# Edge network of a four-layer graph kernel: index loads moved to a DMA queue, half of the weighting moved to VectorE, pairs of instructions merged, and more buffers in a later stage

## The chip, the cores and the metric

The kernel runs on 1 core of one Trainium2 chip. The metric is the time of one execution in microseconds (us), lower is better. The engines are called as the profile calls them: PE (TensorE, with PEld for its weight loads), DVE (VectorE), ACT (ScalarE), POOL (GpSimd) and SP (SyncE, here a DMA queue only).

## What is computed

Four graph layers on 6250 nodes of 128 features and 206250 edges, sorted by target node. Two stages are touched by the change; the others are left as they were.

```python
h = jnp.maximum(_layernorm(x, axis=-1), 0.0)
x = x + _L0_gnn_ref(h, edge_index, edge_weight, ...)      # the edge network
...
def _L0_gnn_ref(x, edge_index, edge_attr, w1, b1, g1, be1, w2, b2, g2, be2):
    ef = jnp.concatenate([x[source], x[target]], axis=1)
    h = jax.nn.leaky_relu(layer_norm(ef @ w1 + b1, g1, be1), SLOPE)
    h = jax.nn.leaky_relu(layer_norm(h @ w2 + b2, g2, be2), SLOPE)
    h = h * edge_attr[:, None]
    return jax.ops.segment_sum(h, target, num_segments=N)
...
# in _L2_gnn_ref, the attention layer
    weighted = alpha_mean[:, None] * h_proj[col]
    h_prime = segment_sum(weighted, row, num_segments=num_nodes)
```

## The kernel before

**Edge network** (`edge_mlp`, L989). Edges are worked through in 202 units of S = 8 rows of 128 edges; a unit has two halves q of G = 4 rows. Each engine has its own queue and works strictly in order; they meet at semaphores. `skewed` (L878) writes out for each engine one iteration k after another, in which each stage works on unit k minus its lag, in the order in which the stages are listed. For unit u:

- POOL, `gathers` (L1039): eight indirect DMAs fetch the source rows (`ga`, two buffers p), by indices in the tile `stage`.
- ACT, `indices` (L1130), lag -2: copies the eight index columns into `stage`, after `u_ready` says that PE has used the buffer of unit u - 2. In ACT's queue this stands behind the four `root` groups of the iteration.
- PE, `layer1` (L1194), lag 0: waits for the eight gathers and puts them into `psU` (L1200), then adds the target's part with one-hot matrices (L1202) for each *visit* of a 128-node tile, and ends with L1206 (`u_ready`). A unit has one visit, or two where it straddles a tile boundary.
- DVE, `lookup.vector` (L346), lag 0: the one-hot matrices of the targets for `layer1`, in one buffer.
- ACT, `root1`, `root2` (L1147, L1151), lags 0 and 1: the squared sums of a half (L1138) and the square root (L1144), for either normalisation; the listed order is root1 q0, root2 q0, root1 q1, root2 q1.
- DVE, `normal1` (L1081), lag 1: waits for both roots, a reciprocal (L1083), then the product y for each half (L1089).
- PE, `turn` (L1184), lag 1: eight transposes into `psT` (L1191). ACT, `affine1` (L1155), lag 1: scale and shift, one instruction for each half (L1161). DVE, `leaky1` (L1092), lag 1: one instruction for each half (L1097). PE, `layer2` (L1209), lag 1.
- DVE, `normal2` (L1100, products L1106) and `message` (L1111; L1113, L1118), lag 2.
- ACT, `weigh` (L1164), lag 2: eight instructions (L1171) multiply the messages by the edges' weights, into one of two buffers, after `unit_done` says that this buffer's sums are done.
- DVE, `scatter.vector` (L414, L404), lag 3: one-hot matrices for the sums, and the sum of the visit before. PE, `sums` (L449), lag 3: the sums of a visit.

The orders of the queues in an iteration are so: PE turn(k-1), layer1(k), layer2(k-1), sums(k-3). DVE normal1(k-1), lookup(k), normal2(k-2), leaky1(k-1), message(k-2), scatter(k-3). ACT affine1(k-1), the four root groups, indices(k+2), weigh(k-2).

**Attention sum** (`stream_sum`, L762). 101 units of S = 16 rows come from HBM in order, four buffers ahead. ACT, `scaling` (L789), multiplies each row by its weight into `scaled`, which has two buffers; for unit u it waits until PE has begun unit u - 1 (`unit_done`, counted at L439). PE sums a unit's visits (L449), DVE makes the one-hot matrices (L414).

Of the kernel before, what the change touches and what calls it, by code (L numbers as in the profile page):

```python
# [15 lines left out]
P = 128  # L16
# [745 lines left out]
def stream_sum(nc, z, table, keyF, weightF, out, sorted_edges, S):  # L762
# [5 lines left out]
    with ExitStack() as ctx:  # L768
        m = Mem(nc, ctx, "sum_attention")
        data = m.sb("values", [P, R, S, C])  # L770
        scaled = m.sb("values_scaled", [P, 2, S, C])
        landed = [m.sem(f"landed{b}") for b in range(R)]
# [3 lines left out]
        with nc.Block() as block:  # L776
            @block.sync
            def _(sp):
                def load(u, b):
                    if not (isinstance(u, int) and u < R):  # L780
                        sp.wait_ge(scaled_ready, u * S - (R - 1) * S)
                        sp.sem_inc(waited, 1)
                    rows = sorted_edges[bass.ds(u * (S * P), S * P), 0:C]
                    sp.dma_start(data[:, b, :, :], rows.rearrange("(j p) f -> p j f", p=P)).then_inc(landed[b], 16)
                in_rounds(sp, load, NS, R)

            @block.scalar
            def _(act):
                def scaling(u, b):  # L789
                    act.wait_ge(landed[b], (u - b) * (16 // R) + 16)  # L790
                    if not peeled(u):
                        act.wait_ge(scatter.unit_done, 2 * u)
                    for j in range(S):
                        act.activation(scaled[:, b % 2, j, :], data[:, b, j, :], ACT.Copy,  # L794
                                       scale=weightF[:, bass.ds(u * S + j, 1)]).then_inc(scaled_ready, 1)
# [193 lines left out]
def edge_mlp(nc, z, tabA, table, w2, b2, g1, be1, g2, be2):  # L989
# [4 lines left out]
    with ExitStack() as ctx:  # L994
        m = Mem(nc, ctx, "mlp")
        ga = m.sb("ga", [P, 2, S, C])
        stage = m.sb("index_stage", [P, 2, S], I32)
        staged, waited = m.sem("staged"), m.sem("waited")
        y = m.sb("y", [P, 2, G, C])
# [28 lines left out]
        var2, std2, r2, y2_ready, y3_ready = (m.sem(s) for s in ("var2_ready", "std2_ready", "r2_ready", "y2_ready", "y3_ready"))  # L1028
        weighted_each = m.sem("weighted_each")
        out_ready, weighted_ready, cleared = m.sem("out_ready"), m.sem("weighted_ready"), m.sem("cleared")  # L1030
# [3 lines left out]
        with nc.Block() as block:  # L1034
            @block.gpsimd
            def _(pool):
                pool.memset(z.SUM[:], 0.0).then_inc(cleared, 1)

                def gathers(u, p):  # L1039
                    pool.wait_ge(staged, u + 1)  # L1040
                    pool.sem_inc(waited, 1)
# [7 lines left out]
            def _(sp):  # L1049
# [5 lines left out]
                sp.dma_start(rowsb[:, 2, :], b2.partition_broadcast(P)).then_inc(w_in, 16)  # L1055
                pairs(z, sp, lambda u, p: lookup.sync(sp, u, p, u_ready, 2), NS)

            @block.vector
            def _(dve):
# [21 lines left out]
                def normal1(u, p):  # L1081
                    dve.wait_ge(std1, u * 2 + 2)
# [9 lines left out]
                def leaky1(u, p, q):  # L1092
                    g = u * 2 + q
                    dve.wait_ge(v_ready, g + 1)
                    if not opening(u):
                        dve.wait_ge(h_ready, g - 1)
                    dve.scalar_tensor_tensor(out=zT[:, q, :, :], in0=vT[:, q, :, :], scalar=SLOPE, in1=vT[:, q, :, :],  # L1097
                                             op0=ALU.mult, op1=ALU.max).then_inc(z_ready, 1)

                def normal2(u, p):  # L1100
                    dve.wait_ge(std2, u * 2 + 2)
                    dve.reciprocal(rstd[:, :, 1, :], std[:, :, 1, :]).then_inc(r2, 1)
# [8 lines left out]
                def message(u, p):  # L1111
# [4 lines left out]
                    if not opening(u):  # L1116
                        dve.wait_ge(weighted_ready, u * 2)
                    dve.scalar_tensor_tensor(out=out[:], in0=y3[:], scalar=SLOPE, in1=y3[:], op0=ALU.mult, op1=ALU.max  # L1118
                                             ).then_inc(out_ready, 1)

                dve.wait_ge(cleared, 1)
                scatter.start_vector(dve)
                skewed(dve, NS, (normal1, 1), (lambda u, p: lookup.vector(dve, u, p), 0),
                       (normal2, 2), (lambda u, p: leaky1(u, p, 0), 1), (lambda u, p: leaky1(u, p, 1), 1), (message, 2),
                       (lambda u, p: scatter.vector(dve, u * S, u * 4), 3))
                scatter.finish_vector(dve)

            @block.scalar
            def _(act):
                def indices(u, p):  # L1130
                    if not peeled(u):
                        act.wait_ge(u_ready, u * 2 - 2)
                    act.activation(stage[:, p, :], z.srcI[:, bass.ds(u * S, S)], ACT.Copy).then_inc(staged, 1)

                def root(u, q, layer, squares, var_sem, std_sem, used):
                    g = u * 2 + q
# [18 lines left out]
                def affine1(u, p):  # L1155
                    for q in range(2):
                        g = u * 2 + q
                        act.wait_ge(t_ready, g + 1)
                        if not opening(u):
                            act.wait_ge(z_ready, g - 1)  # L1160
                        act.activation(vT[:, q, :, :], psT[:, q, :].rearrange("p (j e) -> p j e", j=G), ACT.Identity,  # L1161
                                       bias=cols[:, 1:2], scale=cols[:, 0:1]).then_inc(v_ready, 1)

                def weigh(u, p):  # L1164
                    if not peeled(u):
                        act.wait_ge(scatter.unit_done, u * 2)
                    for q in range(2):
                        g = u * 2 + q
                        act.wait_ge(out_ready, u + 1)
                        for j in range(G):  # L1170
                            act.activation(weighted[:, p, q * G + j, :], out[:, q, j, :], ACT.Copy,  # L1171
                                           scale=z.one_w[:, bass.ds(g * G + j, 1), 1]).then_inc(weighted_each, 1)
                        act.wait_ge(weighted_each, g * G + G)
                        act.sem_inc(weighted_ready, 1)

                act.wait_ge(w_in, 6 * 16)
                indices(0, 0)
                indices(1, 1)
                skewed(act, NS, (affine1, 1), (lambda u, p: root1(u, p, 0), 0), (lambda u, p: root2(u, p, 0), 1),
                       (lambda u, p: root1(u, p, 1), 0), (lambda u, p: root2(u, p, 1), 1), (indices, -2), (weigh, 2))  # L1180

            @block.tensor
            def _(pe):
                def turn(u, p):  # L1184
                    for q in range(2):
                        g = u * 2 + q
                        pe.wait_ge(y_ready, g + 1)
                        if not opening(u):
                            pe.wait_ge(v_ready, g - 1)
                        for j in range(G):  # L1190
# [31 lines left out]
                def sums(u, p):  # L1222
                    scatter.tensor(pe, u * S, u * 4, lambda j: weighted[:, p, j, :],
                                   lambda j: pe.wait_ge(weighted_each, u * S + (j + 1)))
                pe.wait_ge(w_ready, 2)
# [1091 lines left out]
```

## Time and profile before

| | us |
|---|---|
| median of 3 runs | 13155.57 (13146.71 to 13156.12) |
| profiled execution | 13166.32 |
| its span | 13164.7 |
| edge network, first gather to last sum | about 140 to 2830 |
| attention sum | about 10379 to 11025 |

How to read it: of each engine the profile gives the instructions with start and duration, the idle time before each, and what ended that idle time. "issue" as a releaser means that the engine's own sequencer was not yet there. A group's mean is that of one instruction; where several run in line, each starts a little before the one ahead has ended, so that the step from start to start is shorter than the duration. An engine that is 70 to 80% busy in a stage can still set its pace, if its idle time is a part of its own loop.

### The profile page before, as it was taken

How to read it: one execution, taken by the hardware profiler on the slowest of the kernel's cores; microseconds unless marked ns; L12 is line 12 of the kernel's file. 1: busy time of each engine (PE TensorE's matmuls, PEld its weight loads, DVE VectorE, ACT ScalarE, POOL GpSimd, SP SyncE). 2: the span in 40 equal slices, each digit the busy share in tenths (PEclk: the TensorE clock that was granted, in tenths of full speed). 3: DMA queues.
4: the chain of work that ended last, by engine and by line, in shares of the span. 5: the costliest groups of instructions: out<-in, count | busy, mean ns of one | idle time of the engine just before them, and what ended most of it. 6: DMA issues, size and time to landing. Idle time of an engine off the chain costs nothing. (4 is left out here: it accounts for less than half of the span.)

```text
span 13164.7 us, 249756 instructions
## 1 busy us (share of the span) xinstructions
PE 7438.5 (57%) x53283; PEld 6638.2 (50%) x53485; DVE 6467.4 (49%) x18807; ACT 5700.8 (43%) x20909; POOL 8045.2 (61%) x8159
## 2 busy tenths in 40 slices
PE   5787777854444444444445985555552486444443
PEld 4666666644444444443335874444441386333343
DVE  6788787875555452222224883333334775222222
ACT  4777777753333330000004985555552375222222
POOL 4666676657777776777774006777773002777776
PEclk8999999976666666666667996777765798666666
DMA  2222222222222222222223223333338363222212
GB/s 68 59 61 60 58 61 59 60 60 77 78 77 78 76 75 58 52 52 51 52 52 62 75 72 102 104 102 103 101 103 67 93 167 97 52 52 52 52 52 57
DMA packets 911960, 950.69 MB, mean 72 GB/s; under 512 B 389311, under 2 KB 650396, under 8 KB 911772
## 3 DMA queue, kind: packets, MB, share of 16 engines
q0 software_dynamic: 260160, 534.29, 15.2%
q1 hardware_dynamic: 651740, 415.73, 13.0%
q8 instruction: 21, 0.34, 0.0%
q14 instruction: 39, 0.32, 0.0%
HBM read 813.62 MB, written 135.81 MB: 72 GB/s over the span
## 5 line engine op out<-in xcount | busy, mean ns | idle before, releaser
L656 POOL DMA_INDIRECT sum_sage_rows<-tabH,sum_sage_index_stage x3232 | 3059.2, 947 | 1172.0 <-issue 1005.3
L449 PE MATMUL sum_sage_acc<-sum_sage_rows,sum_sage_onehot 128*128 128x130 f32 (+1 forms) x8000 | 1725.1, 405 | 2097.6 <-DMA sum_sage_rows<-tabH,sum_sage_index_stage 2066.6
L449 PEld LDWEIGHTS sum_sage_acc<-sum_sage_rows,sum_sage_onehot 128*128 128x128 f32 x8000 | 1617.9, 310 | 2181.6 <-issue 2173.9
L1043 POOL DMA_INDIRECT mlp_ga<-tabA,mlp_index_stage x1616 | 1794.2, 1110 | 848.0 <-issue 478.5
L656 POOL DMA_INDIRECT sum_gcn_rows<-tabX,sum_gcn_index_stage x1616 | 1536.0, 951 | 1222.7 <-SPq L640 704.5
L414 DVE SCALAR_TENSOR_TENSOR sum_sage_onehot<-kept_dstF,kept_tile_base,sum_sage_iota_row 128x512 f32<-128x512 f32 x1000 | 734.7, 747 | 2488.3 <-PE sum_sage_acc L449 2436.8
L1823 POOL DMA_INDIRECT sorted_edges<-sort_record,sort_rank x1616 | 1575.4, 975 | 584.4 <-issue 486.8
L449 PE MATMUL sum_gcn_acc<-sum_gcn_rows_scaled,sum_gcn_onehot 128*128 128x128 f32 x4000 | 854.9, 403 | 1208.2 <-ACT sum_gcn_rows_scaled L678 1207.6
L449 PEld LDWEIGHTS sum_gcn_acc<-sum_gcn_rows_scaled,sum_gcn_onehot 128*128 128x128 f32 x4000 | 801.1, 307 | 1262.1 <-issue 1257.8
L414 DVE SCALAR_TENSOR_TENSOR sum_gcn_onehot<-kept_dstF,kept_tile_base,sum_gcn_iota_row 128x512 f32<-128x512 f32 x500 | 369.5, 747 | 1623.3 <-PE sum_gcn_acc L449 1621.4
L678 ACT ACTIVATE sum_gcn_rows_scaled<-sum_gcn_rows,kept_one_w 128x128 f32<-128x128 f32 x1616 | 494.1, 388 | 1500.9 <-DMA sum_gcn_rows<-tabX,sum_gcn_index_stage 1500.9
L671 ACT ACTIVATE sum_sage_index_stage<-kept_srcI 128x8 int32 (+1 forms) x404 | 81.0, 201 | 1511.8 <-PEq L439 1511.8
L1988 PE MATMUL sort_psV<-sort_value_query_parts,sort_target_onehot 128*128 x6000 | 633.2, 292 | 172.8 <-DVE sort_target_onehot L346 171.5
L1988 PEld LDWEIGHTS sort_psV<-sort_value_query_parts,sort_target_onehot 128*128 128x128 bf16 x6000 | 576.5, 134 | 266.7 <-issue 257.6
L449 PE MATMUL mlp_acc<-mlp_msg_weighted,mlp_onehot 128*128 128x128 f32 x4000 | 555.6, 297 | 269.7 <-DVE mlp_onehot L414 268.9
L449 PEld LDWEIGHTS mlp_acc<-mlp_msg_weighted,mlp_onehot 128*128 128x128 f32 x4000 | 510.9, 207 | 309.6 <-issue 308.3
L1138 ACT ACTIVATE mlp_squares<-mlp_psU 128x128 f32<-128x128 f32 x1616 | 421.4, 274 | 490.1 <-PE mlp_psU L1206 485.6
L794 ACT ACTIVATE _attention_values_scaled<-sum_attention_values,by_source_weightF 128x128 f32<-128x128 f32 x1616 | 477.6, 388 | 308.7 <-PEq L439 157.5
L449 PE MATMUL sum_attention_acc<-_attention_values_scaled,sum_attention_onehot 128*128 128x128 f32 x4768 | 561.5, 278 | 83.0 <-ACT _attention_values_scaled L794 71.0
L1764 PE MATMUL query_sums_acc<-query_sums_prod,query_sums_low_onehot 128*128 128x196 f32 x3232 | 586.7, 335 | 20.0 <-ACT query_sums_low_onehot L1735 18.5
L449 PEld LDWEIGHTS sum_attention_acc<-_attention_values_scaled,sum_attention_onehot 128*128 128x128 f32 x4768 | 542.8, 193 | 101.8 <-issue 101.8
L1979 PE MATMUL sort_psG<-sort_next_place_parts,sort_lowT 128*128 128x49 f16 x3232 | 208.6, 197 | 673.4 <-DVE sort_picked L1895 496.9
(409 smaller groups left out, 16763.8 us busy)
## 6 DMA issues: line engine op xcount, KB each, us to landing
sum_attention_values<-sorted_edges SPq DMA_DIRECT2D x101, 1024.0 KB
mlp_target_rows<-dst_row SPq DMA_DIRECT2D x202, 256.0 KB
sum_sage_source_rows<-src_row SPq DMA_DIRECT2D x202, 256.0 KB
sum_sage_rows<-tabH,sum_sage_index_stage POOLq DMA_INDIRECT x3232
query_sums_target_rows<-dst_row SPq DMA_DIRECT2D x202, 256.0 KB
sort_target_rows<-dst_row SPq DMA_DIRECT2D x202, 256.0 KB
sort_low_rows<-src_low_row SPq DMA_DIRECT2D x202, 256.0 KB
mlp_ga<-tabA,mlp_index_stage POOLq DMA_INDIRECT x1616
```

The source lines that it names most:

```text
L414: dve.scalar_tensor_tensor(out=self.onehot[:, h * G:h * G + G, :], in0=bcast(self.keyF[:, bass.ds(first + h * G, G)], P), scalar=self.z.ti ...
L449: pe.matmul(self.acc[:, bank, 0:self.width], self.onehot[:, j, :], row(j), start=j == 0, stop=j == S - 1).then_inc(self.product_done, 1)
L656: pool.indirect_dma_start(data[:, q, j, 0:C], None, source, bass.IndirectOffsetOnAxis(ap=stage[:, q, j:j + 1], axis=0),).then_inc(landed[q ...
L671: act.activation(stage[:, q, :], index[:, bass.ds(g * S, S)], ACT.Copy).then_inc(staged, 1)
L678: act.activation(scaled[:, q, j, :], data[:, q, j, :], ACT.Copy, scale=scale[:, bass.ds(g * S + j, 1)]).then_inc(scaled_ready, 1)
L794: act.activation(scaled[:, b % 2, j, :], data[:, b, j, :], ACT.Copy, scale=weightF[:, bass.ds(u * S + j, 1)]).then_inc(scaled_ready, 1)
L1043: pool.indirect_dma_start(ga[:, p, j, :], None, tabA, bass.IndirectOffsetOnAxis(ap=stage[:, p, j:j + 1], axis=0),).then_inc(landed[p], 16)
L1138: ins = act.activation(junk[:, layer, j, :], squares[:, q, j, :], ACT.Square, accum_out=var[:, q, layer, j:j + 1])
L1764: ins = pe.matmul(acc[:], low[:, p, j, :], prod[:, p, j, :], start=False, stop=False)
L1823: pool.indirect_dma_start(sorted_edges, bass.IndirectOffsetOnAxis(ap=rank[:, p, j:j + 1], axis=0), record[:, p, j, :], None).then_inc(scat ...
L1979: ins = pe.matmul(psG[:, q, j, 0:A], lowT[:, p, e, :], place_parts[:, p, i, :], start=i == 0, stop=e == 0 and i == 1)
L1988: return pe.matmul(psV[:, e // 2, e % 2 * W:e % 2 * W + W], onehot, parts[:, bass.ds(tile, 1), i, :].rearrange("p a f -> p (a f)"), start= ...
```

## The change

In the edge network:

- The index columns come by DMA from SP's queue (`indices`, now ahead of the target rows' DMA in SP's loop), after the same `u_ready`; POOL waits for the DMA's semaphore.
- `weigh` on ACT makes the first four rows of a unit alone; the last four are one DVE instruction over 128 x 512 (`weigh_half`), listed last in DVE's iteration, which waits for `unit_done` and for the message.
- `normal1`, `affine1` and `leaky1` make both halves in one instruction (128 x 1024); the square root is taken once for both halves, after the second half's squares.

In the attention sum `scaled` has four buffers; ACT may be four units ahead of PE, and PE's loop is written out over four units.

```diff
@@ stream_sum
-        scaled = m.sb("values_scaled", [P, 2, S, C])
+        scaled = m.sb("values_scaled", [P, R, S, C])
-                    if not peeled(u):
-                        act.wait_ge(scatter.unit_done, 2 * u)
+                    if not (isinstance(u, int) and u < R):
+                        act.wait_ge(scatter.unit_done, 2 * u - 2 * (R - 2))
...
-                in_rounds(pe, products, NS, 2)
+                in_rounds(pe, products, NS, R)
@@ edge_mlp
-                    pool.wait_ge(staged, u + 1)
+                    pool.wait_ge(staged[p], parity_count(u, p))
...
-                pairs(z, sp, lambda u, p: lookup.sync(sp, u, p, u_ready, 2), NS)
+                def indices(u, p):
+                    if not peeled(u):
+                        sp.wait_ge(u_ready, u * 2 - 2)
+                        sp.sem_inc(indexed, 1)
+                    sp.dma_start(stage[:, p, :], z.srcI[:, bass.ds(u * S, S)]).then_inc(staged[p], 16)
+                def lists(u, p):
+                    indices(u, p)
+                    lookup.sync(sp, u, p, u_ready, 2)
+                pairs(z, sp, lists, NS)
...
-                    for q in range(2):
-                        g = u * 2 + q
-                        if not opening(u):
-                            dve.wait_ge(t_ready, g - 1)
-                        dve.tensor_tensor(y[:, q, :, :], psU[:, q, :].rearrange("p (j f) -> p j f", j=G),
-                                          bcast(rstd[:, q, 0, :], C), ALU.mult).then_inc(y_ready, 1)
+                    if not opening(u):
+                        dve.wait_ge(t_ready, u * 2)
+                    dve.tensor_tensor(y[:], psU[:].rearrange("p q (j f) -> p q j f", j=G),
+                                      rstd[:, :, 0, :].unsqueeze(3).to_broadcast([P, 2, G, C]), ALU.mult
+                                      ).then_inc(y_ready, 2)
+                def leaky1(u, p):
+                    dve.wait_ge(v_ready, u + 1)
+                    if not opening(u):
+                        dve.wait_ge(h_ready, u * 2)
+                    dve.scalar_tensor_tensor(out=zT[:], in0=vT[:], scalar=SLOPE, in1=vT[:], op0=ALU.mult, op1=ALU.max
+                                             ).then_inc(z_ready, 2)
...
+                def weigh_half(u, p):
+                    if not peeled(u):
+                        dve.wait_ge(scatter.unit_done, u * 2)
+                    dve.wait_ge(out_ready, u + 1)
+                    dve.tensor_tensor(weighted[:, p, G:S, :], out[:, 1, :, :],
+                                      bcast(z.one_w[:, bass.ds(u * S + G, G), 1], C), ALU.mult).then_inc(weighted_half, 1)
...
-                       (normal2, 2), (lambda u, p: leaky1(u, p, 0), 1), (lambda u, p: leaky1(u, p, 1), 1), (message, 2),
-                       (lambda u, p: scatter.vector(dve, u * S, u * 4), 3))
+                       (normal2, 2), (leaky1, 1), (message, 2),
+                       (lambda u, p: scatter.vector(dve, u * S, u * 4), 3), (weigh_half, 2))
...
-                    act.wait_ge(var_sem, g + 1)
+                    if q == 0:
+                        return
+                    act.wait_ge(var_sem, u * 2 + 2)
-                    act.activation(std[:, q, layer, :], var[:, q, layer, :], ACT.Sqrt, bias=z.eps[:], scale=1.0 / C
+                    act.activation(std[:, :, layer, :], var[:, :, layer, :], ACT.Sqrt, bias=z.eps[:], scale=1.0 / C
...
+                    act.activation(vT[:].rearrange("p q j e -> p (q j e)"), psT[:].rearrange("p q e -> p (q e)"),
+                                   ACT.Identity, bias=cols[:, 1:2], scale=cols[:, 0:1]).then_inc(v_ready, 1)
...
+                    for j in range(G):
+                        act.activation(weighted[:, p, j, :], out[:, 0, j, :], ACT.Copy,
+                                       scale=z.one_w[:, bass.ds(u * S + j, 1), 1]).then_inc(weighted_each, 1)
```

DVE's queue at the end of one iteration of the edge network and the start of the next, of before and then of the change: the one-hot matrices of the sums, the sum itself, and the reciprocal and product of normal1 (L1083 and L1089 before, L1093 and L1097 now).

```order
L414 SCALAR_TENSOR_TENSOR mlp_onehot<-kept_dstF,kept_tile_base,kept_iota_row 128x512
L418 ISA
L404 ISA
L404 REGISTER_ALU
L404 TENSOR_TENSOR first_SUM<-first_SUM,mlp_acc 128x128
L421 ISA
L410 COMPARE_AND_BRANCH
L891 UNCONDITIONAL_BRANCH
L891 ISA
L1083 RECIPROCAL mlp_rstd<-mlp_std 128x2x4
L1088 REGISTER_ALU
L1089 TENSOR_TENSOR mlp_y<-mlp_psU,mlp_rstd 128x512 x2
```

```order
L404 TENSOR_TENSOR first_SUM<-first_SUM,mlp_acc 128x128
L421 ISA
L410 COMPARE_AND_BRANCH
L1134 TENSOR_TENSOR mlp_msg_weighted<-mlp_msg,kept_one_w 128x512
L891 UNCONDITIONAL_BRANCH
L891 ISA
L1093 RECIPROCAL mlp_rstd<-mlp_std 128x2x4
L1096 ISA
L1097 TENSOR_TENSOR mlp_y<-mlp_psU,mlp_rstd 128x1024
```

One instruction, L1134, now stands between the sum and the next unit's reciprocal, and the two products of normal1 are one.

SP's queue in the edge network's loop, of before and then of the change: the DMAs of the target rows (L335) and, new, of the indices (L1061).

```order
L284 UNCONDITIONAL_BRANCH
L284 ISA
L335 ISA
L335 DMA mlp_target_rows<-dst_row 128x1024
L333 REGISTER_ALU
L335 ISA
L335 DMA mlp_target_rows<-dst_row 128x1024
```

```order
L284 UNCONDITIONAL_BRANCH
L284 ISA
L1061 ISA
L1061 DMA mlp_index_stage<-kept_srcI 128x8
L333 ISA
L335 ISA
L335 DMA mlp_target_rows<-dst_row 128x1024
L1059 ISA
L1061 ISA
L1061 DMA mlp_index_stage<-kept_srcI 128x8
L335 ISA
L335 DMA mlp_target_rows<-dst_row 128x1024
```

Each unit's index DMA stands ahead of that unit's target rows, in a queue that does nothing else.

## Rows read from the trace of the kernel before

**Rows 1.** Windows, edge network: stretch, length, busy us (instructions) of PE, PEld, DVE, ACT, POOL; clock.

```profile
140.00:2830.00 2690.00, 2101.89 (x14265) 1787.43 (x14466) 2131.48 (x4523) 1937.33 (x9519) 1794.23 (x1616) 0.94 0.22 59
```

**Rows 2.** Groups by line, DVE, 400 to 2600 us: busy, mean ns | idle before, releasers.

```profile
L414 DVE SCALAR_TENSOR_TENSOR mlp_onehot<-kept_dstF,kept_tile_base,kept_iota_row 128x512 f32<-128x512 f32 x418 | 298.1, 751 | 127.2 <-issue 65.1 <-PE mlp_acc L449 62.2
...
L1118 DVE SCALAR_TENSOR_TENSOR mlp_msg<-mlp_y 128x1024 f32<-128x1024 f32 x168 | 205.8, 1225 | 5.7
```

**Rows 3.** Waits, 400 to 2600 us: who waited for whom, us in total, times, longest.

```profile
POOL mlp_ga L1043 <- ACT mlp_index_stage L1133: 309.0, 113, 7.7
...
DVE mlp_target_onehot L346 <- PE mlp_psU L1202: 111.7, 68, 8.2
PE mlp_psU L1200 <- DMA mlp_ga<-tabA,mlp_index_stage: 103.9, 60, 4.0
...
DVE mlp_rstd L1083 <- ACT mlp_std L1144: 87.6, 47, 5.1
...
DVE mlp_onehot L414 <- PE mlp_acc L449: 62.2, 54, 4.2
...
DVE mlp_zT L1097 <- ACT mlp_vT L1161: 16.5, 50, 0.5
```

**Rows 4.** Timeline, DVE, one iteration with single visits: start, us, instruction [idle before].

```profile
1505.10 0.20 DVE L1083 RECIPROCAL mlp_rstd<-mlp_std 128x8 f32<-128x8 f32 x1
1505.42 1.29 DVE L1089 TENSOR_TENSOR mlp_y<-mlp_psU,mlp_rstd 128x512 f32<-128x512 f32 x2
1506.99 0.88 DVE L346 TENSOR_SCALAR mlp_target_onehot<-mlp_target_rows,kept_node_col 128x512 f32<-128x512 int16 x2 [0.28 <-issue]
...
1510.10 1.28 DVE L1097 SCALAR_TENSOR_TENSOR mlp_zT<-mlp_vT 128x512 f32<-128x512 f32 x2
1511.30 1.22 DVE L1113 TENSOR_TENSOR mlp_y<-mlp_y,mlp_rowsb 128x1024 f32<-128x1024 f32 x1
...
1514.10 1.41 DVE L414 SCALAR_TENSOR_TENSOR mlp_onehot<-kept_dstF,kept_tile_base,kept_iota_row 128x512 f32<-128x512 f32 x2 [0.32 <-issue]
...
1515.62 0.20 DVE L1083 RECIPROCAL mlp_rstd<-mlp_std 128x8 f32<-128x8 f32 x1
```

**Rows 5.** Timeline, DVE and PE, around units with two visits.

```profile
1489.08 1.47 DVE L414 SCALAR_TENSOR_TENSOR mlp_onehot<-kept_dstF,kept_tile_base,kept_iota_row 128x512 f32<-128x512 f32 x2 [0.84 <-PE mlp_acc L449]
...
1492.02 1.18 PE L1191 MATMUL mlp_psT<-kept_ident,mlp_y 128*128 128x128 f32 x8
...
1496.03 1.19 DVE L346 TENSOR_SCALAR mlp_target_onehot<-mlp_target_rows,kept_node_col 128x512 f32<-128x512 int16 x2 [2.26 <-PE mlp_psU L1202]
```

**Rows 6.** Timelines of PE, ACT and DVE, the way of one late gather.

```profile
1498.74 0.19 PE L1206 MATMUL mlp_psU<-kept_zero_wide,kept_zero 128*128 128x4 bf16 x2
...
1505.60 0.20 ACT L1133 ACTIVATE mlp_index_stage<-kept_srcI 128x8 int32 x1
...
1520.76 3.75 PE L1200 MATMUL mlp_psU<-mlp_ga,kept_ident 128*128 128x512 f32 x4 [2.79 <-DMA mlp_ga<-tabA,mlp_index_stage]
...
1531.79 0.20 DVE L1083 RECIPROCAL mlp_rstd<-mlp_std 128x8 f32<-128x8 f32 x1 [5.09 <-ACT mlp_std L1144]
```

**Rows 7.** Timeline at the edge network's start, SP and DVE: a small DMA and who waits for it.

```profile
135.56 0.43 SPq L1055 DMA_DIRECT2D mlp_rowsb<-in_L_gnn_b_dram  x1
...
140.37 0.29 DVE L1062 TENSOR_REDUCE mlp_w_mean<-mlp_w 128x1 f32<-128x128 f32 x1 [9.93 <-DMA mlp_rowsb<-in_L_gnn_b_dram]
```

**Rows 8.** The gathers: their group on the page, and two of the timeline of POOL.

```profile
L1043 POOL DMA_INDIRECT mlp_ga<-tabA,mlp_index_stage x1616 | 1794.2, 1110 | 848.0 <-issue 478.5 <-ACT mlp_index_stage L1133 369.5
...
1507.90 0.95 POOL L1043 DMA_INDIRECT mlp_ga<-tabA,mlp_index_stage  x1 [0.30 <-issue]
...
1510.41 2.93 POOL L1043 DMA_INDIRECT mlp_ga<-tabA,mlp_index_stage  x1 [0.30 <-issue]
```

**Rows 9.** Waits, attention sum, 10400 to 11000 us.

```profile
ACT _attention_values_scaled L794 <- PEq L439: 149.8, 46, 3.3
...
PE sum_attention_acc L449 <- ACT _attention_values_scaled L794: 67.3, 91, 0.8
```

More of the change, by code:

```diff
@@ L790, in scaling @@
                     act.wait_ge(landed[b], (u - b) * (16 // R) + 16)
-                    if not peeled(u):
-                        act.wait_ge(scatter.unit_done, 2 * u)
+                    if not (isinstance(u, int) and u < R):
+                        act.wait_ge(scatter.unit_done, 2 * u - 2 * (R - 2))
                     for j in range(S):
-                        act.activation(scaled[:, b % 2, j, :], data[:, b, j, :], ACT.Copy,
+                        act.activation(scaled[:, b, j, :], data[:, b, j, :], ACT.Copy,
                                        scale=weightF[:, bass.ds(u * S + j, 1)]).then_inc(scaled_ready, 1)
@@ L997, in edge_mlp @@
         stage = m.sb("index_stage", [P, 2, S], I32)
-        staged, waited = m.sem("staged"), m.sem("waited")
+        staged, waited, indexed = [m.sem(f"staged{p}") for p in range(2)], m.sem("waited"), m.sem("indexed")
         y = m.sb("y", [P, 2, G, C])
@@ L1081, in normal1 @@
                 def normal1(u, p):
[L1082 removed]
+                    dve.wait_ge(std1, u + 1)
                     dve.reciprocal(rstd[:, :, 0, :], std[:, :, 0, :]).then_inc(r1, 1)
                     dve.wait_ge(r1, u + 1)
[L1085 to L1098 removed]
+                    if not opening(u):
+                        dve.wait_ge(t_ready, u * 2)
[8 more added lines that the diff above has]
+                                             ).then_inc(z_ready, 2)
                 def normal2(u, p):
[L1101 removed]
+                    dve.wait_ge(std2, u + 1)
                     dve.reciprocal(rstd[:, :, 1, :], std[:, :, 1, :]).then_inc(r2, 1)
@@ L1129, in _ @@
             def _(act):
[L1130 to L1133, printed above, removed]
                 def root(u, q, layer, squares, var_sem, std_sem, used):
-                    g = u * 2 + q
+                    if q == 1 or not opening(u):
+                        act.wait_ge(var_sem, u * 2 + q)
                     for j in range(G):
@@ L1155, in affine1 @@
                 def affine1(u, p):
[L1156 to L1162, printed above, removed]
+                    act.wait_ge(t_ready, u * 2 + 2)
+                    if not opening(u):
+                        act.wait_ge(z_ready, u * 2)
+                    act.activation(vT[:].rearrange("p q j e -> p (q j e)"), psT[:].rearrange("p q e -> p (q e)"),
+                                   ACT.Identity, bias=cols[:, 1:2], scale=cols[:, 0:1]).then_inc(v_ready, 1)
                 def weigh(u, p):
@@ L1166, in weigh @@
                         act.wait_ge(scatter.unit_done, u * 2)
[L1167 to L1174, printed above, removed]
+                    act.wait_ge(out_ready, u + 1)
+                    for j in range(G):
+                        act.activation(weighted[:, p, j, :], out[:, 0, j, :], ACT.Copy,
+                                       scale=z.one_w[:, bass.ds(u * S + j, 1), 1]).then_inc(weighted_each, 1)
+                    act.wait_ge(weighted_each, u * G + G)
+                    act.sem_inc(weighted_ready, 1)
                 act.wait_ge(w_in, 6 * 16)
-                indices(0, 0)
-                indices(1, 1)
                 skewed(act, NS, (affine1, 1), (lambda u, p: root1(u, p, 0), 0), (lambda u, p: root2(u, p, 0), 1),
-                       (lambda u, p: root1(u, p, 1), 0), (lambda u, p: root2(u, p, 1), 1), (indices, -2), (weigh, 2))
+                       (lambda u, p: root1(u, p, 1), 0), (lambda u, p: root2(u, p, 1), 1), (weigh, 2))
             @block.tensor
@@ L1188, in turn @@
                         if not opening(u):
-                            pe.wait_ge(v_ready, g - 1)
+                            pe.wait_ge(v_ready, u)
                         for j in range(G):
@@ L1222, in sums, with wait_row @@
                 def sums(u, p):
-                    scatter.tensor(pe, u * S, u * 4, lambda j: weighted[:, p, j, :],
-                                   lambda j: pe.wait_ge(weighted_each, u * S + (j + 1)))
+                    def wait_row(j):
+                        if j < G:
+                            pe.wait_ge(weighted_each, u * G + (j + 1))
+                        elif j == G:
+                            pe.wait_ge(weighted_half, u + 1)
+                    scatter.tensor(pe, u * S, u * 4, lambda j: weighted[:, p, j, :], wait_row)
                 pe.wait_ge(w_ready, 2)
```

5 lines of the change are left out of this document (3 added, 2 removed).

## Prediction

> **What bounds the kernel now.** The sum is made against the profiled execution, 13166.32 us; the median of the runs shown, 13155.57, lies 10.75 us below it, and what I find as a difference is taken off the median. The two stages of the change are read apart. First the windows give each engine's load in the edge network [rows 1]: of 2690 us DVE is busy 2131 (79%), PE 2102, ACT 1937, POOL 1794. No engine is full, so the next view is the groups by line, for counts, then the waits, where one looks for who is held up by whom. Between 400 and 2600 us there are 168 units (one message each), so 2200 / 168 = 13.10 us a unit, and 418 / 2 = 209 visits, so 41 of the 168 have two visits [rows 2]; over all 202 units that makes 49. DVE waited there 87.6 us for the square roots, 111.7 and 62.2 for PE, 16.5 for ACT's affine step [rows 3]: 278 us, or 1.65 of the 13.10 us. So DVE's own loop, with its issue gaps, is 11.45 us a unit.
>
> The timeline of DVE shows that loop bare: an iteration with single visits runs from reciprocal to reciprocal in 1515.62 - 1505.10 = 10.52 us, with no idle time but two issue gaps of 0.28 and 0.32 [rows 4]. Two visits add waits that belong to the work: 2.26 us where the second visit's target one-hot waits for PE to read the first, and 0.84 where the sums' one-hot does the same [rows 5]. They account for 41 x 2.26 = 93 of the 111.7 us and 41 x 0.84 = 34 of the 62.2. **DVE sets the pace most of the time**; what it loses besides is 87.6 + 16.5 + 28 + 19 = 151 us in 168 units, 181 in 202.
>
> Where does that loss come from? The rows of one late gather tell. PE ended a unit's layer1 at 1498.93; ACT wrote the indices two units on at 1505.60 to 1505.80, 6.9 us later, as four root groups stood ahead in its queue. The gathers so begun came so late that PE waited 2.79 us, then ran L1200 in 3.75 us, and DVE waited 5.09 us for the roots behind it [rows 6]. POOL waited for indices 113 times in 168 units, 309 us, PE for gathers 60 times, 104 us [rows 3].
>
> **The change, part by part.**
>
> *Indices by SP.* This removes 0.2 us from ACT, which doesn't matter, and the 6.9 us between layer1 and the indices. In its place comes a DMA. Its bounds: no sooner than its issue, 0.43 us; no later than the 4.8 us from the issue of the last of six small loads, at 135.56, to the start of DVE which waited for it, at 140.37 [rows 7]. The new DMA is the smaller and has the queue to itself apart from one load a unit, so I take the middle, 2.6 us. The gathers then start 6.9 - 2.6 = 4.3 us sooner (2.1 to 6.4 at the bounds), more than the 2.79 us by which PE was kept waiting. On SP's queue the target rows' DMA is moved behind the index DMA's issue, 0.43 us; it is fetched two units ahead, so that costs nothing unless DVE comes to wait for it, and then 0.43 us a unit at most, 87 us in all.
>
> *What this frees.* With gathers in time, DVE's wait for the roots (87.6 us) should go, and with ACT's shorter queue its wait for affine (16.5) and the rest of its wait for PE's sums (28); of the 19 us left of the lookup I take half. That is 141.6 us in 168 units, x 202 / 168 = **170 us gained**; the bounds are 85 (half of the sum) and 181 (all of it).
>
> *weigh_half on DVE.* 202 instructions of 128 x 512 on SBUF with a repeated operand. The nearest row is L1113, the same operation on twice the elements, 1.22 us, so 0.61; two one-hot instructions of this size take 1.41 in line, 0.70 each [rows 4]. I take 0.61. It stands where DVE's queue had no idle time, so it lies on the path whenever DVE sets the pace: 202 x 0.61 = **123 us lost**. If its offset and two waits are not run ahead of the sum's add, a gap like the 0.32 us ahead of L414 comes on top: (0.70 + 0.32) x 202 = 206 us, the upper bound. Its wait for `unit_done` asks that PE has begun the sums of unit k-3; PE begins them when the first one-hot L414 is there, just before, so I cost it at nothing. If PE is late, what is queued behind it is normal1, which needs roots of an even later PE step.
>
> *Merged pairs.* leaky1: two in line take 1.28 us, one instruction of twice the elements 1.22 as L1113: 202 x 0.06 = 12 us gained. normal1: nothing, since behind it L346 has an issue gap of 0.28 us while the sequencer loads the visit table; at most 0.07 x 202 = 14. But PE's eight transposes, which began 0.19 us after the first half of y, now wait for both: they ended at 1493.20, 0.72 us after y's end at 1492.48 [rows 4, 5], and would end 0.19 + 1.04 = 1.23 after it. Where DVE waits for layer1, in 49 units, this costs 49 x 0.5 = **25 us**; elsewhere PE has the time.
>
> *ACT.* It loses four weightings, two roots and the indices each unit. As it is 72% busy and not what DVE will wait for, nothing more is counted than the affine wait above.
>
> *POOL.* A gather takes 0.95 us, as the one at 1507.90; the one at 1510.41 took 2.93, begun while DVE ran leaky1 (1510.10 to 1511.38) and going on through L1113; the mean is 1.11 [rows 4, 8]. So gathers are drawn out while DVE runs instructions with two operands in SBUF. weigh_half is one more of these: of 5.1 us of such in an iteration (1.28 + 1.22 + 1.23 + 1.41) it makes 12% more, and the stretch is 8 x 0.16 = 1.3 us a unit, so 0.16 us. POOL's own need is (1794.2 + 478.5) / 202 = 11.25 us a unit, 11.4 then, below DVE's 12.9: off the path. The Trainium skill, "GPSIMD Engine Reference", section Specifications, says that GpSimd shares its SBUF interfaces with VectorE and contends with VectorE instructions that have two SBUF inputs; it speaks against moving work from ScalarE to such an instruction. By it alone every gather could meet one, which is the last rival below.
>
> *Attention sum.* PE waited 91 times for `scaled`, 67.3 us, 0.74 each and 0.8 at most; ACT waited 46 times for PE, 3.3 us at most [rows 9]. A true wait would vary, and ACT, which waits for PE in half of the units, is ahead. So the 0.74 us is PE's own gap between units, and more buffers only move where ACT waits: 0 us, at most 101 x 0.74 = 75 gained; nothing lost unless the longer loop costs issue time, under 0.1 us a unit or 10.
>
> **Sum:** -170 + 123 - 12 + 25 = **-34 us**: 13155.57 - 34 = 13122. A unit comes to 13.10 - 34 / 202 = 12.93 us. DVE is then full: its roots are late next.
>
> **Rivals.**
>
> *Forecast: late gathers go, DVE pays for weigh_half; 13122.* For it: DVE's iterations without idle time [rows 4], and the 4.3 us. Chance 0.46.
>
> *Same: three quarters of the gain.* Gathers of 2.93 us and units with two visits still make PE late now and then: -128 + 123 - 12 + 25 = +8, 13164. Against it: PE's waits are of 1.7 us on average, less than the 2.1 us won at worst. Chance 0.34.
>
> *Slower: the index DMA, L1061, lands too late.* If it takes as long as ACT's queue did, 6.9 us behind layer1, late gathers stay, with all of the 87.6 us for the roots; only 0.6 x (16.5 + 28) x 1.2 = 32 is won, and about 56 units (47 x 202 / 168) hide weigh_half in the wait, 34 us. Then -32 - 34 + 123 - 12 + 25 = +70, 13226. It decides from about 4.1 us on (6.9 - 2.79). For it: the 4.8 us; against it: six loads queued there. Chance 0.13.
>
> *Attention gains as meant:* 13122 - 75 = 13047. Against it, the equal 0.74 us. Chance 0.04.
>
> *POOL becomes the bound.* If the mean gather rose to 1.47 us, half of the 2.93, with 0.30 between two, that is 8 x 1.77 = 14.2 us a unit: 202 x (14.2 - 13.1) = +222, 13378. It decides when the mean gather passes 12.9 / 8 - 0.30 = 1.31 us. Chance 0.03.
>
> **Numbers.** A measurement of this kernel tells about 0.2%, 26 us, from no change. Faster by more: the forecast and the attention case, 0.50; within: 0.34; slower: 0.13 + 0.03 = 0.16. The range goes from 13070 (all 181 won and half of the attention's 75) to 13200 (weigh_half at 0.96 us with the forecast's gain, 13193, and half way into the slower case). The forecast's own range is 13097 (181 won, and 14 from normal1) to 13155 (155 won, and 0.70 us for weigh_half).
>
> **What would show it.** Right: waits of POOL for indices under 1 us a unit; DVE's wait for the roots below 20 us; L1134 at 0.6 to 0.75 us with no idle time ahead; a single-visit iteration of about 11.1 us; the attention sum still 646 us with the 0.74 us gaps. Wrong: DVE waiting at L1134 for PE, roots still waited for by the 80 us, gathers with a mean above 1.3 us, or a stage of attention much under 640 us.

## The result and the profile after

The changed kernel takes 13078.48 us, median of 3 runs (13073.15 to 13078.74), against 13155.57: a ratio of 0.9942 with a 95% interval of [0.992, 0.9965]. That is 77 us less, where 34 less was forecast. The time lies in the range that was given, 13070 to 13200, but below 13097 to 13155, the forecast's own. Taken again beside the experiments below, the kernel before had medians of 13145.45 (19 runs) and 13144.36 (20 runs), 10 and 11 us under the three runs here, so the gain is probably nearer 66 or 67 us than 77. The profiled span is 13076.8 us.

Nearly all of the difference lies in the edge network: from its first instruction to its last it takes 2611.6 us instead of 2680.5, 69 less, which fits the smaller figures. The attention sum takes 645.4 instead of 645.8. The two profiled spans differ by 88 us; nearly all of the other 19 lies in three gather-paced stages that the change leaves alone (two neighbour sums and a sort). A run that has these stages unchanged too, e4 below, shows the same 20 us in its profile and no gain in its time, so they vary from execution to execution and are no part of the explanation.

The same window as [rows 1]: stretch, length, busy us (instructions) of PE, PEld, DVE, ACT, POOL; clock. The stretch holds some 79 us of the next stage now, 9 before, so the sums are only a first look.

```profile
140.00:2830.00 2690.00, 2072.88 (x14529) 1748.43 (x14529) 2260.58 (x4464) 1522.21 (x8031) 1975.15 (x1640) 0.97 0.24 62
```

DVE went from 79% to 84%, ACT from 72% to 57%, POOL from 67% to 73%: work was moved onto the engine that set the pace, and the kernel is faster all the same. The groups of DVE between 400 and 2600 us show the moved work, L1134, at 0.685 us with next to no idle time ahead (0.4 us in 172 units); the prediction took 0.61:

```profile
L414 DVE SCALAR_TENSOR_TENSOR mlp_onehot<-kept_dstF,kept_tile_base,kept_iota_row 128x512 f32<-128x512 f32 x426 | 304.9, 752 | 83.6 <-issue 50.3 <-PE mlp_acc L449 33.0
L1097 DVE TENSOR_TENSOR mlp_y<-mlp_psU,mlp_rstd 128x1024 f32<-128x1024 f32 x173 | 211.9, 1225 | 34.9 <-DVE mlp_rstd L1093 34.9
...
L1134 DVE TENSOR_TENSOR mlp_msg_weighted<-mlp_msg,kept_one_w 128x512 f32<-128x512 f32 x172 | 117.9, 685 | 0.4
```

The waits of the same stretch (who waited for whom: us in total, times, longest) answer to [rows 3]:

```profile
POOL mlp_ga L1043 <- DMA mlp_index_stage<-kept_srcI: 141.9, 159, 3.5
...
DVE mlp_target_onehot L346 <- PE mlp_psU L1210: 123.6, 84, 2.8
...
DVE mlp_y L1097 <- DVE mlp_rstd L1093: 34.9, 173, 0.2
DVE mlp_onehot L414 <- PE mlp_acc L449: 33.0, 41, 0.8
...
PE mlp_psU L1208 <- DMA mlp_ga<-tabA,mlp_index_stage: 0.9, 2, 0.4
```

PE no longer waits for gathers (103.9 us before), DVE's 87.6 us for the square roots and 16.5 for affine have no row any more, and the wait of L414 for PE is down from 62.2 to 33.0, which is the part that the units with two visits carry. POOL waits for indices 0.83 us a unit instead of 1.84. One row is new: normal1, one instruction now, waits 0.20 us for the reciprocal just ahead of it on its own engine.

DVE's timeline, an iteration with single visits and, first, the wait of a second visit:

```profile
1504.67 0.52 DVE L346 TENSOR_SCALAR mlp_target_onehot<-mlp_target_rows,kept_node_col 128x512 f32<-128x512 int16 x1 [2.70 <-PE mlp_psU L1210]
...
1514.32 0.20 DVE L1093 RECIPROCAL mlp_rstd<-mlp_std 128x8 f32<-128x8 f32 x1
1514.71 1.23 DVE L1097 TENSOR_TENSOR mlp_y<-mlp_psU,mlp_rstd 128x1024 f32<-128x1024 f32 x1 [0.20 <-DVE mlp_rstd L1093]
1516.26 0.92 DVE L346 TENSOR_SCALAR mlp_target_onehot<-mlp_target_rows,kept_node_col 128x512 f32<-128x512 int16 x2 [0.32 <-issue]
...
1519.39 1.22 DVE L1105 SCALAR_TENSOR_TENSOR mlp_zT<-mlp_vT 128x1024 f32<-128x1024 f32 x1
1520.52 1.22 DVE L1121 TENSOR_TENSOR mlp_y<-mlp_y,mlp_rowsb 128x1024 f32<-128x1024 f32 x1
...
1524.62 0.28 DVE L404 TENSOR_TENSOR first_SUM<-first_SUM,mlp_acc  x1
1524.82 0.68 DVE L1134 TENSOR_TENSOR mlp_msg_weighted<-mlp_msg,kept_one_w 128x512 f32<-128x512 f32 x1
1525.42 0.19 DVE L1093 RECIPROCAL mlp_rstd<-mlp_std 128x8 f32<-128x8 f32 x1
```

From reciprocal to reciprocal it takes 11.10 us instead of 10.52 [rows 4]: a bare iteration is 0.58 us longer, L1134's 0.60 and the merged leaky1's and normal1's small change. The second visit's wait is 2.70 us instead of 2.26 [rows 5]. The mean unit, though, went from 13.1 to 12.8 us (172 units in 2200 us). So the gain is all in iterations that had waited.

The granted clock of TensorE rose too, and that is a part of the cause which the prediction left out. Of its two levels, 2.4 GHz (1.00 in the windows) and 1.2 (0.50), the windows of 400 to 2600 us show this mean, before and after (the last figure but two):

```profile
400.00:2600.00 2200.00, 1738.42 (x11880) 1481.71 (x12048) 1763.25 (x3731) 1606.80 (x7893) 1493.52 (x1343) 0.95 0.23 60
400.00:2600.00 2200.00, 1751.19 (x12339) 1477.95 (x12340) 1870.76 (x3649) 1263.95 (x6708) 1664.91 (x1378) 0.99 0.24 62
```

In [rows 6] PE stood idle 2.79 us for a late gather, and L1200 then took 3.75 us; the granted clock was 0.55 between 1520.76 and 1527.50. The timeline of PE before has the same work one unit earlier, at a granted clock of 1.00:

```profile
1507.28 1.88 PE L1200 MATMUL mlp_psU<-mlp_ga,kept_ident 128*128 128x512 f32 x4
1509.00 1.95 PE L1202 MATMUL mlp_psU<-first_H,mlp_target_onehot 128*128 x16
```

Behind the late gather L1202 took 3.19 us. So (3.75 - 1.88) + (3.19 - 1.95) = 3.1 of the 5.09 us that DVE then waited for the roots come from the lower clock, not from the lateness itself. The groups by line, 400 to 2600 us, before and after, show it for the whole stretch, in the mean of 657 ns against 593:

```profile
L1200 PE MATMUL mlp_psU<-mlp_ga,kept_ident 128*128 128x512 f32 x672 | 357.0, 657 | 104.0 <-DMA mlp_ga<-tabA,mlp_index_stage 103.9
L1208 PE MATMUL mlp_psU<-mlp_ga,kept_ident 128*128 128x512 f32 x688 | 323.9, 593 | 0.9 <-DMA mlp_ga<-tabA,mlp_index_stage 0.9
```

The way of one set of indices, on which the forecast was built [rows 6]. The timeline of PE, the end of a unit's layer1:

```profile
1507.29 0.19 PE L1214 MATMUL mlp_psU<-kept_zero_wide,kept_zero 128*128 128x4 bf16 x2
```

The timeline of SP's queue, the index DMA that this releases:

```profile
1507.73 0.52 SPq L1061 DMA_DIRECT2D mlp_index_stage<-kept_srcI  x1
```

The timeline of POOL, the first gather behind it, and two that the last section comes back to:

```profile
1510.21 1.04 POOL L1043 DMA_INDIRECT mlp_ga<-tabA,mlp_index_stage  x1 [2.77 <-DMA mlp_index_stage<-kept_srcI]
...
1518.48 0.94 POOL L1043 DMA_INDIRECT mlp_ga<-tabA,mlp_index_stage  x1 [0.30 <-issue]
1519.73 2.83 POOL L1043 DMA_INDIRECT mlp_ga<-tabA,mlp_index_stage  x1 [0.30 <-issue]
```

Layer1 ends at 1507.48 and the first gather starts 2.73 us later; with ACT the indices alone took 6.9 us. The forecast assumed 2.6 for the indices.

### The profile page after: what moved, and what is told of

It is laid out like the page before. It is cut to its first block and busy times, and to the rows that moved or that the text cites. A ratio compares the mean times of both kernels' runs of the same rounds, so it can differ in the third digit from the quotient of the medians.

```text
span 13076.8 us, 246608 instructions
## 1 busy us (share of the span) xinstructions
PE 7399.7 (57%) x53484; PEld 6588.9 (50%) x53485; DVE 6539.6 (50%) x18605; ACT 5249.9 (40%) x19293; POOL 8188.5 (63%) x8159
## 5 line engine op out<-in xcount | busy, mean ns | idle before, releaser
L1043 POOL DMA_INDIRECT mlp_ga<-tabA,mlp_index_stage x1616 | 1950.2, 1207 | 624.6 <-issue 463.7
L414 DVE SCALAR_TENSOR_TENSOR sum_sage_onehot<-kept_dstF,kept_tile_base,sum_sage_iota_row 128x512 f32<-128x512 f32 x1000 | 734.7, 747 | 2481.7 <-PE sum_sage_acc L449 2426.7
L414 DVE SCALAR_TENSOR_TENSOR sum_gcn_onehot<-kept_dstF,kept_tile_base,sum_gcn_iota_row 128x512 f32<-128x512 f32 x500 | 369.7, 747 | 1619.1 <-PE sum_gcn_acc L449 1617.2
L449 PE MATMUL mlp_acc<-mlp_msg_weighted,mlp_onehot 128*128 128x128 f32 x4000 | 517.3, 283 | 247.7 <-DVE mlp_onehot L414 246.8
L449 PEld LDWEIGHTS mlp_acc<-mlp_msg_weighted,mlp_onehot 128*128 128x128 f32 x4000 | 472.3, 194 | 292.0 <-issue 291.9
```

The costliest lines, as they stand in the source:

```text
L414: dve.scalar_tensor_tensor(out=self.onehot[:, h * G:h * G + G, :], in0=bcast(self.keyF[:, bass.ds(first + h * G, G)], P), scalar=self.z.ti ...
L449: pe.matmul(self.acc[:, bank, 0:self.width], self.onehot[:, j, :], row(j), start=j == 0, stop=j == S - 1).then_inc(self.product_done, 1)
L1043: pool.indirect_dma_start(ga[:, p, j, :], None, tabA, bass.IndirectOffsetOnAxis(ap=stage[:, p, j:j + 1], axis=0),).then_inc(landed[p], 16)
```

## Experiments

What is open is what each part of the change is worth. The theory: late gathers were DVE's loss, and weigh_half is a cost that lies on the path. The rivals: the gain comes from ACT's shorter queue, or weigh_half is free. Gains are against the kernel before as it was taken beside each run.

**e1: the change without `weigh_half`.** ACT weighs all eight rows, as before.

```diff
-                       (lambda u, p: scatter.vector(dve, u * S, u * 4), 3), (weigh_half, 2))
+                       (lambda u, p: scatter.vector(dve, u * S, u * 4), 3))
-                    for j in range(G):
+                    for q in range(2):
+                        for j in range(G):
```

> The changed kernel with one part undone: all eight rows are weighted on ACT again, the rest of the change stays. Theory (DVE sets the pace of the changed kernel; weigh_half's step of 0.60 us lies on its path): 202 x 0.60 = 121 us less, so about 12960, or up to 13000 if POOL's gathers (8 x (1.21 + 0.29) = 12.0 us a unit) come next; a unit falls from 12.80 to 12.2 to 12.4 us. Rival (the gain came from ACT's shorter queue, which brings the roots in time): with 1.3 us more on ACT the wait for the roots comes back, 13078 or above.

12979.72 us, 0.9871 [0.9855, 0.9888]: 166 us less than before. Without `weigh_half` the rest of the change is worth more than twice as much. Its price is the difference between this run and the change: 99 us between the medians, 100 between the two edge networks (2511.2 against 2611.6), and 89 if either gain is taken against its own before, of which the change's had three runs alone. ACT, with all eight weightings, still costs DVE next to nothing: DVE waits for the roots 2.9 us in 2000.

**e2: only the indices by SP**, all else as before.

```diff
-                       (lambda u, p: root2(u, p, 1), 1), (indices, -2), (weigh, 2))
+                       (lambda u, p: root2(u, p, 1), 1), (weigh, 2))
-                pairs(z, sp, lambda u, p: lookup.sync(sp, u, p, u_ready, 2), NS)
+                pairs(z, sp, lists, NS)
```

> The kernel before with one part of the change alone: the index columns come by DMA from SP's queue. Theory (late gathers were the loss): DVE's waits for the roots, 87.6 us in 400 to 2600, fall below 20 and the rest of its waits with them; 110 to 160 us less, 12995 to 13045, below the changed kernel. Rival (ACT's queue has to be shorter as well): under 50 us less, 13105 or above, roots still waited for.

13008.91 us, 0.9893 [0.9876, 0.9909], 137 less. Its waits, 400 to 2400 us (160 units):

```profile
DVE mlp_rstd L1093 <- ACT mlp_std L1149: 25.2, 23, 1.2
...
PE mlp_psU L1203 <- DMA mlp_ga<-tabA,mlp_index_stage: 0.3, 1, 0.3
```

PE waits for no gather, yet DVE still waits 25.2 us for the roots, where under 20 in a longer stretch was expected. ACT's queue is not what held them up: ahead of every one of these waits ACT had stood idle for layer1, for 1.9 to 2.6 us. Layer1 was late because PE ran at the lower clock. One such wait, from the timelines of PE, ACT and DVE:

```profile
489.56 2.05 PE L449 MATMUL mlp_acc<-mlp_msg_weighted,mlp_onehot 128*128 128x128 f32 x16 [0.45 <-DVE mlp_onehot L414]
...
504.02 3.10 PE L449 MATMUL mlp_acc<-mlp_msg_weighted,mlp_onehot 128*128 128x128 f32 x16 [1.96 <-DVE mlp_onehot L414]
...
512.15 0.28 ACT L1143 ACTIVATE mlp_squares<-mlp_psU 128x128 f32<-128x128 f32 x1 [2.54 <-PE mlp_psU L1209]
...
516.37 0.20 DVE L1093 RECIPROCAL mlp_rstd<-mlp_std 128x8 f32<-128x8 f32 x1 [1.13 <-ACT mlp_std L1149]
```

PE had waited 1.96 us for a one-hot; the granted clock was 0.50 from 505 to 507 us, and the sixteen products that took 2.05 us an iteration earlier took 3.10. With the transposes behind them (1.67 us instead of 1.17) that makes 1.55 us, more than the 1.13 that DVE then waited. Counted over 400 to 2600 us by what PE did in the 9 us up to layer1's end, all 25 waits for the roots in this run (27.1 us) follow a stretch at the lower level without a wait for a gather. Of the 88 us before, about 61 follow a late gather and the lower level together, 20 the lower level alone, 7 a late gather alone. So that wait had two causes, late gathers and PE's clock. The index DMA alone gives 137 of the 196 us that e5 reaches.

**e3: only `weigh_half`**, all else as before; `weigh` on ACT makes four rows.

```diff
-                       (lambda u, p: scatter.vector(dve, u * S, u * 4), 3))
+                       (lambda u, p: scatter.vector(dve, u * S, u * 4), 3), (weigh_half, 2))
```

> The kernel before with one part alone: the second half of the messages weighted on DVE in one instruction, nothing else. Theory (DVE's path grows by 0.6 us a unit except where it waits for the roots): 60 to 120 us more, 13215 to 13275. Rival (relief of ACT is what pays, its index copy comes 1.5 us sooner in the queue): 20 to 80 us less, 13075 to 13135.

13173.17 us, 1.0022 [1.0012, 1.0032], 28 more, under the 60 to 120 expected. Its waits, 400 to 2400 us (152 units), say why:

```profile
PE mlp_psU L1206 <- DMA mlp_ga<-tabA,mlp_index_stage: 127.6, 86, 3.4
...
DVE mlp_rstd L1083 <- ACT mlp_std L1152: 6.7, 3, 2.2
```

The wait for the roots fell from 87.6 us (2200 us) to 6.7, although PE waits for gathers more than before. The added instruction was paid for mostly out of a wait that DVE had anyway; what ACT's four fewer weightings add to that, no run separates. Together with e1: the same instruction costs about 28 us where DVE waits, and some 100 where the waits are gone.

**e4: only the four buffers** of the attention sum.

```diff
-        scaled = m.sb("values_scaled", [P, 2, S, C])
+        scaled = m.sb("values_scaled", [P, R, S, C])
```

> The kernel before with the attention sum's four buffers alone. Theory (the 0.74 us between units is PE's own): the stage stays at 645 to 647 us, the time within 15 us of 13156. Rival (those gaps are a wait for ACT): up to 75 us less, 13081.

13148.34 us, 1.000 [0.999, 1.0009]; the stage takes 645.3 us. Its wait, 10380 to 11015 us, is whole (0.74 each, as in [rows 9]):

```profile
PE sum_attention_acc L449 <- ACT _attention_values_scaled L794: 68.0, 92, 0.9
```

**e5: e1, with normal1's product in halves again**, to price the merged product by what it makes PE's transposes wait.

```diff
-                    dve.tensor_tensor(y[:], psU[:]...).then_inc(y_ready, 2)
+                    for q in range(2):
+                        dve.tensor_tensor(y[:, q, :, :], psU[:, q, :]...).then_inc(y_ready, 1)
```

> All eight rows weighted on ACT as in the run e1, and normal1's product made in two halves again; indices by SP, merged roots, affine and leaky1 stay. Theory (the merged product makes PE's transposes start later, DVE waits for that in the 49 units with two visits, about 0.4 us each; its reciprocal-to-lookup step is no shorter merged): 20 to 40 us below e1's 12980, so 12940 to 12960. Rival (one instruction in place of two is a gain, or POOL is the bound by now): 12980 or above.

12948.71 us, 0.9848 [0.9835, 0.9862]: 196 less than before, 31 less than e1 by the medians, and faster than both kernels of the case. The second visit's wait is 2.22 us again. The two intervals are each some 20 us wide to either side, so the 31 rests on the mechanism as well: of 201 iterations counted on DVE in either trace, the 48 with a second lookup visit shrank by 0.49 us each, from 14.61 to 14.12, the others by 0.03.

**e6: all eight rows weighted on DVE**, one instruction of 128 x 1024, none on ACT.

```diff
-                    dve.tensor_tensor(weighted[:, p, G:S, :], out[:, 1, :, :],
-                                      bcast(z.one_w[:, bass.ds(u * S + G, G), 1], C), ALU.mult).then_inc(weighted_half, 1)
+                    dve.tensor_tensor(weighted[:, p, :, :], out[:].rearrange("p q j f -> p (q j) f"),
+                                      bcast(z.one_w[:, bass.ds(u * S, S), 1], C), ALU.mult).then_inc(weighted_half, 1)
```

> The changed kernel with weigh_half doubled: all eight rows weighted on DVE in one instruction of 128 x 1024, none on ACT. Theory (DVE sets the pace): its step grows by 0.53 to 0.60 us, 107 to 121 us above the changed kernel's 13078, so 13185 to 13200; gathers are drawn out further, to a mean of 1.3 us. Rival (DVE has slack in the changed kernel): within 30 us of 13078.

13178.43 us, 1.0027 [1.0017, 1.0036]: 100 more than the change, a little under the 107 to 121 expected. With e1 this is a series: no row on DVE 12980, four 13078, eight 13178. The instruction takes 1219 ns now; the gathers' mean stayed at 1184 ns where 1.3 us was expected.

**e7: the change, with normal1's product in halves**, the edit of e5 made in the changed kernel itself.

> The changed kernel with normal1's product in two halves again, nothing else. Theory: 20 to 40 us below the changed kernel's 13078, 13038 to 13058; DVE's wait in the lookup of a second visit falls from 2.7 to 2.3 us. Rival: 13078 or above.

13067.62 us, 0.994 [0.9925, 0.9955], 11 us under the change and not to be told from it: a miss, 20 to 40 less had been expected. The second visit's wait did fall, to 2.27 us, but the gathers' mean rose to 1249 ns (page, costliest groups):

```profile
L1043 POOL DMA_INDIRECT mlp_ga<-tabA,mlp_index_stage x1616 | 2017.7, 1249 | 549.1 <-issue 510.0
```

POOL needs (2017.7 + 510.0) / 202 = 12.5 us a unit then, and waits for indices only 26.8 us in 157 units. It is nearly full, at a period of 12.7 (157 units in 2000 us). But that explains little of the miss: in these 2000 us PE waits for gathers 7.4 us in all, 0.9 at most, and DVE never for the roots. What did grow on DVE is the issue gap ahead of L414, from 45.5 us in the change to 56.6, in 157 units each. That is 0.07 us a unit, and the steps from the reciprocal through the lookup save 0.08, counted from start to start (0.11 in e5 against e1). Why the gap grew was not found.

**e8: `weigh_half` as four instructions with one operand in SBUF and a scalar.** Theory: gathers are longer because weigh_half reads two operands in SBUF.

```diff
-                    dve.tensor_tensor(weighted[:, p, G:S, :], out[:, 1, :, :], bcast(...), ALU.mult)...
+                    for j in range(G):
+                        ins = dve.tensor_scalar(weighted[:, p, G + j, :], out[:, 1, j, :],
+                                                z.one_w[:, bass.ds(u * S + G + j, 1), 1], None, ALU.mult)
```

> The changed kernel with weigh_half as four instructions of 128 x 128 with the weight as a scalar of each partition, so with one streamed operand. Theory (gathers are drawn out while DVE streams two operands from SBUF): the gathers' mean falls from 1.21 us towards the 1.08 us of the run e1; DVE's step grows from 0.60 to 0.8 to 1.04 us, so 13120 to 13170. Rival (any DVE instruction at this place does it): the mean stays at 1.2 us or above.

13138.52 us, 0.9995 [0.9985, 1.0004]. Four of 289 ns cost more than one of 685. The gathers' mean fell from 1207 to 1161 ns, a third of the way to e1's 1079, neither as the theory nor as the rival had it. The run can't decide on the operands, for a reason that stands in the last section.

## Why the prediction was right, and where its sizes were off

The medians form a chain: the kernel before (13144.36, 20 runs), e5, e1, the change.

| term | forecast | measured | from |
|---|---|---|---|
| waits that go, with leaky1 merged | -182 | -196 | e5 less before |
| normal1 merged, transposes later | +25 | +31 | e1 less e5 |
| weigh_half | +123 | +99 | the change less e1 |
| attention | 0 | 0 | e4 |
| sum | -34 | -66 | -77 against 13155.57 |

- *The number*, 13078, lies under the forecast's own range of 13097 to 13155. The range that was given reached down to 13070 for half of the attention's 75 us alone, and e4 shows that the attention gives nothing. That the time falls into it is luck so far; the signs of the other three terms are not.
- *The bound and its cause* held in the main: DVE sets the pace, most of its idle time began with late gathers, and gathers that start 2.7 us after layer1 take PE's wait from 103.9 us to 0.9. L1134 at 0.685 us without idle time, the iteration of 11.10 us, the waits for indices of 0.83 us and the attention sum all came as said.
- *What this frees*, 170 us, was laid to gathers in time and, for the smaller waits, to ACT's shorter queue. The step that failed is "With gathers in time, DVE's wait for the roots (87.6 us) should go". In e2 no gather is late, and 25.2 us in 160 units remain, behind stretches of PE at the lower clock, which no term of the sum has. With the pairs merged as well that wait is 2.9 us (e1) and 0.2 (e5), at a granted clock of 0.98 and 0.99 between 400 and 2600 us; it is 0.96 in e2. What the merges give as a whole, e5 less e2, is 60 us; the forecast counted 12 for leaky1 and, in the 170, the affine wait. About half of the 60 are these waits for the roots. Which of the merges keeps PE at the upper level was not tried.
- *weigh_half* was mis-sized by a fifth: 123 forecast, 99 measured, which is 0.49 us a unit. Its step on DVE's timeline is 0.60 us, as priced. The rest comes back around it: counted from start to start between 400 and 2400 us, the step of normal2's products is 0.06 us shorter a unit than in e1, that of the sum 0.04. With normal1 in halves, e7 less e5, the price is 119.
- *normal1*: a second visit's wait grew by 0.44 us, 0.5 forecast. Not seen ahead: the merged product starts 0.39 us after its reciprocal did, a first half 0.32 [rows 4].
- *POOL* was mis-sized most: 0.16 us a unit of added stretch forecast, (1.207 - 1.110) x 8 = 0.8 measured. It cost nothing: POOL needs (1950.2 + 463.7) / 202 = 11.95 us of the 12.8, and PE waited for gathers 0.9 us.

The page's row for the gathers after, against [rows 8]:

```profile
L1043 POOL DMA_INDIRECT mlp_ga<-tabA,mlp_index_stage x1616 | 1950.2, 1207 | 624.6 <-issue 463.7
```

- *The rivals.* The index DMA was not late. "Three quarters of the gain" had PE wait now and then; it waited 0.9 us. The attention sum kept its gaps (e4). POOL's mean stayed under the 1.31 us from which it would decide, but by less than thought.

## What to carry to other kernels

Before moving work from a half idle engine to the one that sets the pace, price it against the loop as it will be after the other edits, not against the waits of today: the same instruction cost 28 us in e3 and 99 behind e1. An edit that comes in one parcel may hold a gain and a loss; here leaving out weigh_half and the merged product, e5, turns a gain of some 70 us into 196. Merging two instructions saves little on one engine (1.22 us for leaky1 against 1.28) and delays what waits for the first half on another. And where an engine waits for TensorE, read the granted clock of that stretch too: one wait of PE for a gather cost 2.79 us here and, at the lower clock behind it, another 3.1.

## What was not expected of the hardware

How long a gather takes depends on where in DVE's iteration it begins, not on how much DVE does. Of the last two gathers shown from POOL's timeline after, the first takes 0.94 us, the next 2.83. That one begins 0.34 us into leaky1 (1519.39) and ends at 1522.56, in the message that follows L1121.

What ends it is in the rows: L1121 ends at 1520.52 + 1.22 = 1521.74, and the gather 0.82 us later. The long gather of [rows 8] ends at 1513.34, also 0.82 us after L1113 (1512.52, [rows 4]). Between 400 and 2600 us every gather of over 1.05 us after the change, 418 of them, ends 0.81 to 0.84 us after the end of a DVE instruction; before it is 302 of 307, in e1 all 423. So a gather is held until DVE has done the instruction that it met, and where two follow without a break, as leaky1 and L1121 do, it can be held through both. (In e1 69 of the gathers end 0.82 us after leaky1 itself.) That is why leaky1 stands out. A gather that begins while DVE reads PSUM (normal1, normal2) is not held: 331 of them after the change took 0.95 us on average, 1.00 at most.

Counted over the same stretch, 137 gathers begin in leaky1 after the change, 2.83 us each; before it was 150, 1.82 each; in e1 134, 1.71 each. What these lie above 0.945 us makes 258 us after and 131 before, that of all gathers 364 and 225: nine tenths of the growth. In weigh_half itself only 21 gathers begin, 1.26 us each (in e3, 2, and its mean rose as much: 1.215). The first-order effect of weigh_half on POOL is so a shift of phase.

The Trainium skill, "GPSIMD Engine Reference", section Specifications, says that GpSimd contends with VectorE instructions that have two SBUF inputs or run in a 2-port perf mode. The traces agree as to the instructions that read PSUM, and as to those with two inputs in SBUF: L414, L1121, L1134 and the message's L1127 hold gathers. Those that begin in L1127 take 1.05 us on average after the change because 138 of 143 begin 0.9 us or more into its 1.23 us. L346, with one tensor and a column of scalars in SBUF, holds gathers too; whether it runs in such a mode no run here shows. Nor does e8 tell whether one operand is enough: the 96 gathers that begin in its weightings take 0.95 us each, but a weighting is over in 0.29 us. A gather that begins 0.15 us or later into it ends as late unheld (0.15 + 0.95) as held (0.29 + 0.82), and those that begin in the first 0.07 us of an instruction are not held in L414 either.
